# The last attention of a four-layer model: one ring of eight PSUM banks, and a selection on GpSimd in place of the keys-first mask products

## The edit

The two sets of banks and their two lists of releases become one list over all eight banks, in the same order of use: the n-th use takes bank n modulo 8 and waits for the release of use n-8. The keys-first scores of the diagonal pieces are no longer preceded by a mask product; ScalarE takes the exponential of all of them, and then GpSimd sets those of keys after the query to zero in place, one selection of 128 x 512 elements for each of the two diagonal pieces and four strips. The mixing of a block waits for its eight selections. GpSimd's order in a round is four selections, the rotation's add, four selections. The queries-first masks stay. Everything else of the diff only renames the bank functions.

```diff
-        upto, causal = sb("upto", [P, P]), sb("causal", [P, P])
+        causal = sb("causal", [P, P])
         ident16 = sb("ident16", [P, P], BF16)
-        mask = sb("mask", [P, 2, IN_GROUP, P], BF16)
+        mask = sb("mask", [P, IN_GROUP, P], BF16)
...
+        bank_number, bank_free = {}, []
+
+        def add_bank(key, sem_name, count):
+            bank_number[key] = len(bank_free)
+            bank_free.append((sem_name, count))
...
         for n in range(LAST_STEP):
             now = lambda lag: 0 <= n - lag < NB
             if now(4):
                 for t in range(TPB):
...
-                    add_misc(("o", n - 4, t), "divided", TPB * (n - 4) + t + 1)
+                    add_bank(("o", n - 4, t), "divided", TPB * (n - 4) + t + 1)
             for b in range(3):
                 if now(1):
                     for s in range(STRIPS):
-                        add_score(("q", n - 1, b, s), "topped", 12 * (n - 1) + 4 * b + s + 1)
+                        add_bank(("q", n - 1, b, s), "topped", 12 * (n - 1) + 4 * b + s + 1)
                 if now(0) and b < 2:
-                    add_misc(("wr"[b], n), ("cos_done", "sin_done")[b], n + 1)
+                    add_bank(("wr"[b], n), ("cos_done", "sin_done")[b], n + 1)
                 if now(4) and b == 2:
-                    add_misc(("cols", n - 4), "o_cols_ready", n - 3)
+                    add_bank(("cols", n - 4), "o_cols_ready", n - 3)
                 if now(2) and b == 2:
-                    add_misc(("v", n - 2), "v_ready", n - 1)
+                    add_bank(("v", n - 2), "v_ready", n - 1)
                 if now(2):
                     for s in range(STRIPS):
-                        add_score(("k", n - 2, b, s), "exped", 12 * (n - 2) + 4 * b + s + 1)
+                        add_bank(("k", n - 2, b, s), "exped", 12 * (n - 2) + 4 * b + s + 1)
                 if now(3) and b < 2:
-                    add_misc(("mix", n - 3, b), "mixed_copied", 2 * (n - 3) + b + 1)
+                    add_bank(("mix", n - 3, b), "mixed_copied", 2 * (n - 3) + b + 1)
             if now(4):
-                add_misc(("y", n - 4), "stored", n - 3)
+                add_bank(("y", n - 4), "stored", n - 3)
             if now(1):
-                add_misc(("top", n - 1), "top_copied", n)
-
-        def score_bank(*key):
-            return bank[score_number[key] % 6]
-
-        def misc_bank(*key):
-            return bank[6 + misc_number[key] % 2]
-
-        def wait_score(pe, *key):
-            k = score_number[key]
-            if k >= 6:
-                name, count = score_free[k - 6]
+                add_bank(("top", n - 1), "top_copied", n)
+
+        def ring(*key):
+            return bank[bank_number[key] % 8]
+
+        def wait_ring(pe, *key):
+            k = bank_number[key]
+            if k >= 8:
+                name, count = bank_free[k - 8]
                 pe.wait_ge(sem[name], count)
...
-                nc.vector.tensor_copy(mask[:, 0, :, :], wide(causal))
-                nc.vector.tensor_scalar(mask[:, 1, :, :], wide(upto), 1.0, -NEG, ALU.subtract, ALU.mult)
+                nc.vector.tensor_copy(mask[:, :, :], wide(causal))
...
-                        wait_score(pe, "k", i, b, s)
-                    if t == c:
-                        for s in range(STRIPS):
-                            nc.tensor.matmul(score_bank("k", i, b, s), ident16[:, :], mask[:, 1, :, :].rearrange("p g k -> p (g k)"),
-                                             start=True, stop=False, skip_group_check=True)
+                        wait_ring(pe, "k", i, b, s)
                     for g in range(IN_GROUP):
                         for s in range(STRIPS):
                             strip = slice(32 * s, 32 * s + D + 1)
-                            ins = nc.tensor.matmul(score_bank("k", i, b, s)[:, g * P:(g + 1) * P], ka[strip, i % 3, g, c * P:(c + 1) * P],
-                                                   qa[strip, i % 3, g, t * P:(t + 1) * P], start=(t != c), stop=True, skip_group_check=True)
+                            ins = nc.tensor.matmul(ring("k", i, b, s)[:, g * P:(g + 1) * P], ka[strip, i % 3, g, c * P:(c + 1) * P],
+                                                   qa[strip, i % 3, g, t * P:(t + 1) * P], start=True, stop=True, skip_group_check=True)
                             if g == IN_GROUP - 1:
                                 ins.then_inc(sem["turned_scored"], 1)
...
                 def mix(i, half):
                     if half == 0:
                         pe.wait_ge(sem["exped"], 12 * (i + 1))
+                        pe.wait_ge(sem["selected"], 8 * (i + 1))
                         pe.wait_ge(sem["v_ready"], i + 1)
-                    wait_misc(pe, "mix", i, half)
...
             @block.gpsimd
             def _(pool):
-                for i in range(NB):
+                zero_fill = nc.gpsimd.to_reg(0.0)
+
+                def add_rotated(i):
                     pool.wait_ge(sem["cos_done"], i + 1)
                     pool.wait_ge(sem["sin_done"], i + 1)
                     if i >= 2:
                         pool.wait_ge(sem["written"], 16 * (i - 1))
                     nc.gpsimd.tensor_tensor(rot[:, i % 2, :, :], rc[:, :, :], rs[:, :, :], ALU.add).then_inc(sem["roped"], 1)
+
+                def select_past(i, b):
+                    for s in range(STRIPS):
+                        pool.wait_ge(sem["exped"], 12 * i + 4 * b + s + 1)
+                        part = pt[:, i % 2, b, s, :, :]
+                        nc.gpsimd.affine_select(part, part, [[0, IN_GROUP], [1, P]], ALU.is_ge, zero_fill, base=0,
+                                                channel_multiplier=-1).then_inc(sem["selected"], 1)
+
+                for n in range(LAST_STEP):
+                    now = lambda lag: 0 <= n - lag < NB
+                    if now(2):
+                        select_past(n - 2, 0)
+                    if now(0):
+                        add_rotated(n)
+                    if now(2):
+                        select_past(n - 2, 2)
```

More of the change, by code:

```diff
@@ L2481, in small_head_attention_stage @@
         names = ("loaded", "made", "projected", "cos_done", "sin_done", "roped", "written", "v_done", "v_ready", "scored", "topped",
-                 "top_ready", "top_turned", "top_copied", "turned_scored", "exped", "mixed", "mixed_copied", "o_turned", "rec_ready",
+                 "top_ready", "top_turned", "top_copied", "turned_scored", "exped", "selected", "mixed", "mixed_copied", "o_turned", "rec_ready",
                  "divided", "o_cols", "o_cols_ready", "y_done", "stored")
@@ L2532, in small_head_attention_stage @@
             if now(4):
-                add_misc(("y", n - 4), "stored", n - 3)
+                add_bank(("y", n - 4), "stored", n - 3)
             if now(1):
-                add_misc(("top", n - 1), "top_copied", n)
-        def score_bank(*key):
-            return bank[score_number[key] % 6]
-        def misc_bank(*key):
-            return bank[6 + misc_number[key] % 2]
-        def wait_score(pe, *key):
-            k = score_number[key]
-            if k >= 6:
-                name, count = score_free[k - 6]
-                pe.wait_ge(sem[name], count)
@@ L2549, in wait_misc @@
[L2549 to L2552, removed]
+                add_bank(("top", n - 1), "top_copied", n)
[5 more added lines that the diff above has]
+                name, count = bank_free[k - 8]
                 pe.wait_ge(sem[name], count)
         loads = ([(w[n][:, :], dram["L3_attn_W" + n]) for n in w] +
-                 [(wo[:, :], dram["L3_attn_Wo"]), (rope[:, :, :], dram["rope_l3"]), (upto[:, :], dram["upto"]),
+                 [(wo[:, :], dram["L3_attn_Wo"]), (rope[:, :, :], dram["rope_l3"]),
@@ L2607, in turn_mixed @@
                     for t in range(TPB):
-                        wait_misc(pe, "o", i, t)
+                        wait_ring(pe, "o", i, t)
                         for g in range(IN_GROUP):
-                            last = nc.tensor.transpose(misc_bank("o", i, t)[:, g * P:(g + 1) * P], ot[:, g, t * P:(t + 1) * P], core.ident[:, :])
+                            last = nc.tensor.transpose(ring("o", i, t)[:, g * P:(g + 1) * P], ot[:, g, t * P:(t + 1) * P], core.ident[:, :])
                         last.then_inc(sem["o_turned"], 1)
@@ L2617, in scores @@
                     for s in range(STRIPS):
-                        wait_score(pe, "q", i, b, s)
+                        wait_ring(pe, "q", i, b, s)
                     if t == c:
                         for s in range(STRIPS):
-                            nc.tensor.matmul(score_bank("q", i, b, s), ident16[:, :], mask[:, 0, :, :].rearrange("p g k -> p (g k)"),
+                            nc.tensor.matmul(ring("q", i, b, s), ident16[:, :], mask[:, :, :].rearrange("p g k -> p (g k)"),
                                              start=True, stop=False, skip_group_check=True)
@@ L2625, in scores @@
                             strip = slice(32 * s, 32 * s + D)
```

(45 more changed lines are left out.)

## What the kernel has to compute

```python
def _L3_attn_ref(x, Wq, Wk, Wv, Wo):          # x: 16 x 256 x 128
    ...
    H = 16; d_k = 8
    Q = _rope(split_heads(x @ Wq))
    K = _rope(split_heads(x @ Wk))
    V = split_heads(x @ Wv)
    scores = jnp.einsum('bhqd,bhkd->bhqk', Q, K) / jnp.sqrt(jnp.float32(d_k))
    causal = jnp.tril(jnp.ones((S, S), dtype=bool))
    scores = jnp.where(causal[None, None], scores, -jnp.inf)
    attn = jax.nn.softmax(scores, axis=-1)
    out = jnp.einsum('bhqk,bhkd->bhqd', attn, V)
    return out.transpose(0, 2, 1, 3).reshape(B, S, D) @ Wo
```

## Baseline

| | |
|---|---|
| time, median of 3 (lowest to highest) | 5552.33 us (5539.39 to 5568.1) |
| profiled execution: its time, its span | 5558.44 us, 5556.6 us |
| granted TensorE clock, mean | 0.931 |
| busy, share of the span: PE, PEld, DVE, ACT, POOL | 85%, 60%, 67%, 51%, 51% |
| last attention, first to last of its rotation adds and last mixing product | 5092.4 to 5488.7 us |
| 5243 to 5286 us, busy of 43 us: PE, DVE, ACT, POOL | 37.20, 18.17, 16.72, 2.55 us |
| the same stretch, granted clock | 0.96 |
| exponential, 128x512, ScalarE (L2728) | 602 ns, x192 |
| row maxima, 128x512, VectorE (L2794) | 685 ns, x192 |
| write of rotated rows to HBM (L2590), from issue to landing | 2.1 us |

### One profiled run, no edit

One profiled execution on the slowest core, in us unless ns is written; L12 is line 12 of the kernel. 1 busy time (PEld: TensorE's weight loads), 2 busy tenths in 40 slices (PEclk: granted clock), 3 DMA queues, 4 the chain that ended last, 5 costly groups with the idle time before them and its releaser, 6 DMA issues. The chain is left out here.

```text
span 5556.6 us, 143499 instructions
## 1 busy us (share of the span) xinstructions
PE 4727.8 (85%) x57103; PEld 3348.7 (60%) x57103; DVE 3720.3 (67%) x8589; ACT 2827.7 (51%) x6227; POOL 2810.1 (51%) x3349
## 2 busy tenths in 40 slices
PE   7699999999999999999999999854375999845886
PEld 3366666666666666666666666633263667623665
DVE  7677777777777777777777777656725656576442
ACT  2266566666666666666666666521013666641332
POOL 4477667766777667766776676501121333301000
PEclk9799999999999999999999999976587999976997
DMA  0211111111111111111111110000211000000002
GB/s 20 70 29 25 25 34 36 25 25 34 36 24 24 34 36 25 25 34 32 25 25 33 24 25 21 13 23 2 74 53 22 2 2 2 8 18 15 26 26 55
DMA packets 312162, 150.60 MB, mean 27 GB/s; under 512 B 146143, under 2 KB 301003, under 8 KB 311243
## 3 DMA queue, kind: packets, MB, share of 16 engines
q1 hardware_dynamic: 309451, 137.20, 10.2%
q0 software_dynamic: 2048, 4.20, 0.3%
HBM read 101.10 MB, written 27.41 MB: 23 GB/s over the span
## 5 line engine op out<-in xcount | busy, mean ns | idle before, releaser
L1435 POOL TENSOR_TENSOR loc_a<-loc_a,loc_b 128x512 f32<-128x512 f32 x768 | 976.6, 1274 | 231.2 <-DVE loc_b L1511 230.5
L1123 PE MATMUL psum<-loc_wqk,loc_xt 128*128 128x512 f32 x1536 | 828.4, 621 | 15.6 <-issue 4.9
L1186 PE MATMUL psum<-loc_m,xn_rows 128*128 128x128 f32 x6144 | 824.1, 277 | 4.9 <-DVE y_rows L1543 3.0
L1307 ACT ACTIVATE loc_sq<-psum 128x512 f32<-128x512 f32 x768 | 455.1, 593 | 677.8 <-PE psum L1123 677.2
L1460 POOL TENSOR_TENSOR loc_a<-loc_a,loc_rn 128x512 f32<-128x512 f32 x768 | 785.1, 1044 | 0.1
L1186 PEld LDWEIGHTS psum<-loc_m,xn_rows 128*128 128x128 f32 x6144 | 754.5, 193 | 47.5 <-issue 44.8
L1507 DVE TENSOR_TENSOR loc_a<-psum,loc_rope 128x512 f32<-128x512 f32 x768 | 524.1, 682 | 332.8 <-ACT loc_sq L1307 325.4
L1467 POOL TENSOR_TENSOR xn_cols<-xn_cols,loc_rec 128x512 f32<-128x512 f32 x384 | 394.3, 1047 | 683.5 <-DVE loc_rec L1538 683.2
L1344 ACT COPY xn_rows<-psum 128x512 f32<-128x512 f32 x768 | 411.7, 588 | 219.7 <-PE psum L1174 215.8
L1511 DVE TENSOR_TENSOR loc_b<-psum,loc_rope 128x512 f32<-128x512 f32 x768 | 521.8, 679 | 0.0
L1515 DVE TENSOR_REDUCE loc_n<-loc_sq 128x8 f32<-128x512 f32 x768 | 518.1, 675 | 0.0
(11 more groups left out here) (372 smaller groups left out, 8597.2 us busy)
## 6 DMA issues: line engine op xcount, KB each, us to landing
loc_x<-loc_shifted SPq DMA_DIRECT2D x192, 256.0 KB, 4.0
loc_shifted<-y_rows SPq DMA_DIRECT2D x144, 64.0 KB
loc_wqk<-in_L_ffn_Wqkv SPq DMA_DIRECT2D x24, 256.0 KB, 3.8
x_rows<-y_rows SPq DMA_DIRECT2D x96, 64.0 KB
x_rows<-y_rows SPq DMA_DIRECT2D x96, 63.5 KB
moe_w<-in_L_ffn_W SPq DMA_DIRECT2D x16, 256.0 KB, 4.8
l3a_qk<-l3a_rot SPq DMA_DIRECT2D x16, 256.0 KB, 2.1
grp_w<-in_L_ffn_W SPq DMA_DIRECT2D x16, 256.0 KB, 4.2
```

The source lines that it names most:

```text
L1123: nc.tensor.matmul(ring("p", i, unit), xt[:, b % 2, t * P:(t + 1) * P], wqk[:, unit * 512:(unit + 1) * 512], start=True, stop=True).then_i ...
L1186: last = nc.tensor.matmul(y_bank[:, 0:P], u[:, i % 2, h // 2, h % 2, :], m[:, h, :], start=(h == 0), stop=(h == HEADS - 1))
L1307: nc.scalar.activation(sq[:, g % 2, :], ring("p", i, unit), ACT.Square).then_inc(sem["squared"], 1)
L1435: nc.gpsimd.tensor_tensor(part, part, b_[:, g % 2, :], ALU.add).then_inc(sem["added"], 1)
```

## Timing with the edit

The kernel needs nearly the same time, 0.24% less.

| | before | after |
|---|---|---|
| time, median of 20 (lowest to highest) | 5553.8 us (5539.39 to 5575.27) | 5543.27 us (5526.09 to 5561.28) |
| profiled execution: its time, its span | 5558.44, 5556.6 us | 5532.71, 5531.0 us |
| start of the stage (GpSimd's first memset) to the last mixing product | 408.2 us | 393.8 us |
| of it: to the fourth rotation add | 82.5 us | 78.1 us |
| fourth to sixteenth rotation add, twelve rounds | 266.7 us | 268.1 us |

The ratio of after to before is 0.9976 with an interval of 0.9967 to 0.9985: 8 to 18 us less. The two spans differ by 25.6 us, but 10.8 of them stand ahead of the stage (it begins at 5080.52 and 5069.70 us), where no code changed; the stage itself gained 14.4 us, all of it at its two ends. The twelve rounds in the middle took 1.4 us longer.

A forecast was written before the change was run, and what follows sets the result against it. TensorE, busy most of a round, was taken to bound it until the HBM transfers do; 1.7 to 2.3 us per round, 28 to 35 us over some fifteen rounds, plus a few us at the ends, gave 5522 us, range 5492 to 5565.

The forecast's parts named there:

- the removed products: Last attention, each round: two groups of keys-first mask products, 1.02 us each, leave TensorE, counted as 2.0 us saved.
- the waits for banks and the mask products would leave TensorE: Each round: TensorE alone loses 2.0 (products), 1.1 (waits ahead of them) and 1.6 us (stored-output wait), 4 to 5 us.
- the way through HBM would then set the round: GpSimd's add, HBM write and eight reads before the next block's scores limit each round once TensorE saves over 0.6 us.
- The gain per round: Last attention: 1.7 to 2.3 us less per round, given as 28 to 35 us over some fifteen rounds.
- The 0.6 us of slack: Before the next block's scores: reads taken to land at 5282.3, TensorE starts at 5282.89, so about 0.6 us spare.
- The price of a selection: Four GpSimd selections ahead of the add have about 5.2 us: up to 1.3 us each free, 1.63 us delays it 1.2 us.
- the nearest row: Profile row of a one-input operation of the selection's size, 1.63 us, used because no row has a selection.
- The feared case: GpSimd selections of 2.5 us or more: add 5 us late, kernel about 5590 us; slower overall had chance 0.18.
- 24 us for a round: Round length claimed to be exceeded with eight GpSimd selections of 2.5 us or more each.
- The start and the drain of the stage: Last attention's ends: a few us gained where it starts at a low clock and where it drains.

## Looking back

### Why the prediction was wrong

The forecast was 5522 us, 30 us less than before; the kernel took 5543.27 us, a ratio of 0.9976, which is 8 to 18 us less.

**The main cause: without the mask products TensorE's clock fell, and this gave back the gain of the middle rounds.** In the twelve middle rounds of the last attention the granted clock went from 0.96 to 0.80 (0.79 in a second trace), and they took 268.1 us against 266.7. TensorE stood idle for one to two us at a stretch before the change too, 19.5 us in all for the bank of the transposes, and 17.1 us after it for reads from HBM; what the change took away is the eight products of each round. The runs that show it:

- The ring of eight banks alone, with the mask products kept: 18.0 us of waits, clock 0.97, 248.3 us for the twelve rounds, kernel 5527.8 us.
- The whole change with eight products per round put back as work of no use: 18.9 us of waits, 0.97, 248.6 us, 5531.7 us.
- The old banks, with the selection and without these eight products: 17.9 us of waits, 0.81, 279.9 us, 5569.0 us, which is 0.01 to 0.37% slower than before.
- The whole change with six products of no use inside the wait: 3.2 us of waits for reads, 0.97, 231.6 us, 5501.8 us.
- The whole change, scoring with data that had come back a round earlier (those of a neighbouring sequence, so not the model's output): no wait over 0.7 us and none of the eight products, 0.99, 208.3 us, 5468.5 us.

**The step that failed: it counted the removed products only as time saved, 2.0 us per round, and put nothing for what TensorE's clock does without them.** It took the durations of the rows, read where the clock was 0.96, as fixed. The ring alone had shortened the twelve rounds by 18.4 us; leaving out the products and adding the selections lengthened them again by 19.8 us. At the half clock, a group of scores that takes 1.17 us takes 2.09 us, and rounds with much of it take 23 to 25 us. The mean round stayed at 22.3 us, against 22.2.

**That the waits for banks and the mask products would leave TensorE, for 4 to 5 us per round by TensorE alone: right.** The wait for the stored output, 1.63 us per round, is gone, and so are the products. With the transfers off the path a full-clock round took 17.35 us, 4.1 us less than 21.45.

**That the way through HBM would then set the round: right at the full clock.** There TensorE waits 1.8 us for the reads before the next scores, and the round takes 18.46 us (clock 1.00), 1.1 us more than with the transfers off the path. In the rounds at the half clock it is TensorE that is busy nearly throughout, 29.45 of 30 us in the longest such stretch.

**The gain per round, 1.7 to 2.3 us: too small for a full-clock round, which gained 3.0 us.** The 0.6 us of slack ahead of the next scores was read from one round, in which the four reads of keys took 2.43 us to issue. In nine of the twelve rounds before they took 1.33 or 1.34 us, and so they did in the full-clock round after:

```profile
5254.68 1.34 SPq L2596 DMA_DIRECT2D l3a_ka<-l3a_qk  x4
5314.65 1.33 SPq L2582 DMA_DIRECT2D l3a_ka<-l3a_qk  x4
5318.43 0.81 PE L2607 MATMUL psum<-l3a_mask,l3a_ident 128*128 128x512 bf16 x3 [1.79 <-DMA l3a_ka<-l3a_qk]
```

The first line is of the kernel before, the others of the kernel after. With 1.1 us more of slack, the same sum comes to about 3.2 us (an estimate). Its total was loose as well: 1.7 to 2.3 us over fifteen rounds are 26 to 35 us, not 28 to 35.

**The price of a selection, up to 1.3 us free and 1.63 us by the nearest row: too high.** One takes 0.637 us, and four are done before the add that feeds the transfers. With the selections beside useless products the kernel took 5531.7 us, with the ring and products alone 5527.8 us: the selections cost nothing that the intervals show. The feared case, 2.5 us each and a slower kernel, was far off. Its 24 us for a round was not derived: eight at 2.5 us and an add of 1.27 us are 21.3 us.

**The start and the drain of the stage, "a few us": too small.** The part up to the fourth rotation add lost 4.4 us and the part from the sixteenth on 11.4 us, which is more than the measured gain of the stage, 14.4 us. With the ring alone the last part is already down from 59.0 to 51.6 us, and without the products it is 47.6. That the time lies inside the range of 5492 to 5565 us is luck: the rounds that were to give nearly all of the gain gave none, and the two ends gave it.

The Trainium skill, "TensorE: Matmul & The Clock Gate", section "HAM oscillation — how this bites in real kernels", describes a loop in which the wait for the next data lets the clock gate halve TensorE's rate, so that the next work starts slow. The kernel after agrees: after a wait of 2.29 us the clock is 0.50. The run with eight products put back limits it: it has a wait of 1.0 to 2.4 us in each of the twelve rounds, and a mean clock of 0.97. The two runs differ by the eight products of a round. Which property of them counts, their number of rows, their type, their length or their place, was not tried, nor whether the moment at which a wait falls plays a part.

### What to carry to other kernels

When a change removes work from TensorE in a loop that still has waits, look at the granted clock of that loop before and after, not only at the mean of the kernel (0.931 and 0.925 here, against 0.96 and 0.80 in the loop). Work that is taken away may be what kept the clock up. Filling a wait with products of no use made this kernel 41 us faster. Bringing the transfers forward might give up to 75 us; that figure comes from a run that used another sequence's data, so it is a bound and not a gain that a usable kernel has shown. Split a change into its parts: the ring alone gave 0.9947, the selection alone 1.0019, and both together 0.9976, so the ring with the masks left on TensorE was the better kernel.

### What the runs showed that was not expected

- TensorE did fewer instructions in the twelve rounds and was busy 239.9 us in place of 229.0.
- Neither of two conditions lowers the mean clock much by itself (waits of 1 to 2 us with the products: 0.96 and 0.97; no products and no wait over 0.7 us: 0.99), and both together do: 0.80 and 0.81.
- Once at 0.50 the clock could stay there while TensorE was busy almost without a break: some 10 us from 5224 and some 30 us from 5248 in the kernel after.
- GpSimd's selection of 128 x 512 f32 elements, in place, takes 637 ns, half of its two-input add of the same size (1,270 ns).
